# Second half of the folding pack and the projection weights loaded from ScalarE's queue

## What was changed

The second half of the folding pack and the projection weights are no longer issued by SyncE but by ScalarE, as its first two instructions, ahead of its wait for the cleared tiles and its first activation. Sizes, semaphores and readers stay. SyncE issues the first half of the pack, then the turned features of graphs 0 and 1, and then what came behind them before.

```diff
                     half = fold_at["fcwT"].start + H0 // 2 * P
-                    for columns, loaded in ((slice(0, half), sig.fold_loaded), (slice(half, fold_width), sig.fold2_loaded)):
-                        sp.dma_start(fold_sb[:, columns], fold[:, columns]).then_inc(loaded, 16)
+                    sp.dma_start(fold_sb[:, 0:half], fold[:, 0:half]).then_inc(sig.fold_loaded, 16)
                     load_turned(0)
-                    sp.dma_start(fpw_sb[:, :], fpw_in).then_inc(sig.fpw_loaded, 16)
                     load_turned(1)
                     load_neighbours(0)
                     for g in range(2, B):
@@ -797,6 +795,9 @@
                     x3_T=lambda g: copy_out(g + 1, sig.x3T_done, x3T[g % 2][:, :], bank(g, "turn_x3")[:, 0:N],
                                             sig.x3T_ready, [(sig.rows_done[3], g - 1), (sig.V3_done, g - 1)]),
                     values3=values3)
+                second_half = slice(fold_at["fcwT"].start + H0 // 2 * P, fold_width)
+                act.dma_start(fold_sb[:, second_half], fold[:, second_half]).then_inc(sig.fold2_loaded, 16)
+                act.dma_start(fpw_sb[:, :], fpw_in).then_inc(sig.fpw_loaded, 16)
                 act.wait_ge(sig.zeroed, 2)
                 nc.scalar.activation(first_use[:, :], minus_half[:, :], ACT.Exp)
                 for g, name, args in program("scalar"):
```

## What the kernel has to compute

```python
x = _layernorm(x + gnn0(x, adj))        # 8 heads, attention over neighbours
x = _layernorm(x + gnn1(x, adj))
x = _layernorm(x + gnn2(x, adj))
x = _layernorm(x + gnn3(x, adj))        # 4 heads

# gnn0
feat_proj = (feats @ fc_w + fc_b).reshape(bs, n, HEADS, dim).transpose(0, 2, 1, 3)
q = feat_proj @ q_w + q_b
k = feat_proj @ k_w + k_b
attn = softmax(leaky_relu(mask(q + swapaxes(k, -1, -2)), 0.01))
out = (attn @ feat_proj).transpose(0, 2, 1, 3).reshape(bs, n, HEADS * dim)
out = sigmoid(out @ fp_w + fp_b + feats)
```

## The kernel as it stood

| | before |
|---|---|
| time, median of 3 runs | 136.02 us (135.93 to 136.14) |
| time of the profiled execution | 135.84 us |
| its span on the slowest core (core 3) | 134.1 us |
| spans of the eight cores | 131.5 to 134.1 us |
| TensorE busy | 122.3 us (91%) |
| VectorE busy | 114.7 us (86%) |
| ScalarE busy | 92.0 us (69%) |
| GpSimd busy | 53.4 us (40%) |
| DMA | 5.49 MB |

### Profiler output for the unedited kernel

How to read it: one execution, slowest core, us unless ns; L and a number is a source line. 1 busy time by engine, 2 the same in 40 slices (tenths; PEclk the granted TensorE clock), 3 DMA queues, 4 the chain that set the end, 5 groups by cost and what they waited for, 6 DMA issues and landing times.

```text
span 134.1 us, 2700 instructions; the slowest of 8 cores (131.5 to 134.1 us)
## 1 busy us (share of the span) xinstructions
PE 122.3 (91%) x787; PEld 91.5 (68%) x787; DVE 114.7 (86%) x387; ACT 92.0 (69%) x223; POOL 53.4 (40%) x95
## 2 busy tenths in 40 slices
PE   6999999999999999999999999999998897888710
PEld 2389564679579975999898978777686754645210
DVE  6736279997999999999999989589789997999991
ACT  4002279999999889969832596765699678999300
POOL 2000408406003892095076276914341634182341
PEclk9995599999999999999999999999999999999985
DMA  4699971000000000000000000000000000001012
GB/s 128 178 287 232 329 234 45 5 0 0 2 0 5 0 0 0 7 0 2 0 5 0 0 0 0 10 0 0 0 0 0 0 5 0 0 0 39 7 39 78
DMA packets 4574, 5.49 MB, mean 41 GB/s; under 512 B 336, under 2 KB 3920, under 8 KB 4560
## 3 DMA queue, kind: packets, MB, share of 16 engines
q1 hardware_dynamic: 4560, 5.32, 13.8%
HBM read 4.79 MB, written 0.52 MB: 40 GB/s over the span
## 4 chain that ended last, share of the span: by engine, by line
PE 79%; DVE 8%; ACT 7%; issue 3%; POOLq 1%; DVEq 0%; POOL 0%; ACTq 0%
PE bank L538 22%; PE bank L525 11%; PE bank L550 6%; PE bank L577 5%; DVE Wt L960 3%; ACT Wt L725 3%; PE bank L486 3%; PE bank L650 3%; PE bank L508 3%; PE bank L622 3%; PE bank L568 3%; PE bank L594 3%; PE bank L456 3%; PE bank L559 3%; PE bank L475 2%
## 5 line engine op out<-in xcount | busy, mean ns | idle before, releaser
L725 ACT ACTIVATE Wt<-bank,minus_E,E 128x256 f32<-128x256 f32 x96 | 46.1, 578 | 0.4 <-PE bank L508 0.2
L960 DVE SCALAR_TENSOR_TENSOR Wt<-Wt,E,limit 128x256 f32<-128x256 f32 x96 | 44.3, 524 | 0.1
L538 PE MATMUL bank<-G,Wt 128*128 128x129 f32 x256 | 31.8, 276 | 0.0
L538 PEld LDWEIGHTS bank<-G,Wt 128*128 128x128 f32 x256 | 30.3, 191 | 1.6 <-issue 1.1
L525 PE MATMUL bank<-Wp,xT 128*128 128x512 f32 x32 | 16.8, 624 | 0.0
L982 DVE SCALAR_TENSOR_TENSOR zsum<-bank,rden,zsum 128x128 f32<-128x128 f32 x56 | 15.5, 343 | 0.3
L1159 POOL TENSOR_TENSOR row_R<-row_R 40x256 f32<-40x256 f32 (+1 forms) x6 | 4.7, 787 | 18.6 <-ACT row_R L697 18.6
L681 ACT COPY G<-bank 128x512 f32<-128x512 f32 x16 | 9.4, 602 | 2.1 <-PE bank L525 2.0
L508 PE MATMUL bank<-row_R,select 72*128 72x256 bf16 x48 | 9.1, 277 | 0.7 <-POOL row_R L1162 0.6
L622 PE MATMUL bank<-Wt,V 128*64 128x256 f32 x64 | 9.2, 390 | 0.2 <-DVE Wt L960 0.2
L1127 POOL TENSOR_TENSOR x_twice<-zsum,x_twice 128x256 f32<-128x256 f32 x3 | 3.1, 1030 | 14.6 <-ACT zsum L742 14.6
(11 more groups left out here) (143 smaller groups left out, 239.7 us busy)
## 6 DMA issues: line engine op xcount, KB each, us to landing
adjT<-adjT SPq DMA_DIRECT2D x4, 256.0 KB, 10.0
late_sb<-late SPq DMA_DIRECT2D x1, 833.0 KB, 12.2
rows_sb<-row_pack SPq DMA_DIRECT2D x1, 704.0 KB, 10.4
xT<-xT SPq DMA_DIRECT2D x4, 128.0 KB, 6.9
fpw_sb<-fpw SPq DMA_DIRECT2D x1, 512.0 KB, 7.1
x_in<-x SPq DMA_DIRECT2D x4, 128.0 KB, 11.3
out<-x SPq DMA_DIRECT2D x4, 128.0 KB, 1.8
fold_sb<-fold SPq DMA_DIRECT2D x1, 320.0 KB, 3.4
```

What stands on the lines that cost most here:

```text
L538: mm = pe.matmul(out_bank[:, k:k + GV], Wt[p][:, m, h, n * P:(n + 1) * P], G[p][:, m, h, :], start=m == 0, stop=m == NB - 1)
L725: nc.scalar.activation(weight_buffer[s][p][:, m, h, :], bank(g, f"spread{s}", c)[:, k * N:(k + 1) * N], ACT.Relu, scale=E[s][p][:, m, h:h ...
L960: nc.vector.scalar_tensor_tensor(out=w, in0=w, scalar=E2[s][p][:, m, h:h + 1], in1=limit[g][:, m, :], op0=ALU.add, op1=ALU.min).then_inc(s ...
```

## Forecast, written ahead of the run

The prediction took gapless TensorE work to bound the first 20 us, loads mattering only as a step's last wait. Its terms summed to 0.0 to -0.2 us on 136.02 us: 135.9 us, range 135.0 to 136.9 us.

## Timing with the edit

Change in run time: +0.6%.

| | before | after |
|---|---|---|
| time, median of 13 runs | 135.99 us (135.76 to 136.14) | 137.36 us (135.76 to 137.97) |
| profiled execution: time | 135.84 us | 136.82 us |
| its spans, fastest to slowest core | 131.5 to 134.1 us | 131.1 to 135.0 us |
| TensorE busy on the slowest core | 122.3 us | 121.3 us |

The change made the kernel slower: ratio 1.006, 95% interval 1.0036 to 1.0083. That ratio leaves out four executions of the changed kernel (137.59, 137.84, 137.89 and 137.97 us) that were counted as slow ones, although their slowest cores (135.8 to 136.2 us) took no longer than those of the others over 137.5 us (135.8 and 136.0 us). All 13 together have their median 1.0% above that before. The kernel before varies by 0.4 us from execution to execution, the changed one by 2.2 us.

A forecast was written before the change was run, and what follows sets the result against it.

The forecast's parts named there:

- TensorE starts its weight products behind products of zeros and not behind a load: Before the sixteen 2-column products at 6.54 us: zero products ran back to back, with no row showing a wait for the pack.
- moves nothing: Second half of the folding pack, read from the middle of the sixteen 2-column products: its landing was to change no time.
- the moved half: Second half of the pack, counted as 264 KB beside 512 KB on ScalarE's queue, 776 KB together.
- the later loads of SyncE: Loads left on SyncE's queue: claimed to be issued 0.86 us sooner and to have slack.
- the clock turn out either way: Slowest core: a half-speed stretch could be shorter or longer, so its clock could help or hurt; no size given.
- case for slower: At 144 KB/us, 1,552 KB land at about 11.5 us, TensorE waits 1.6 us, time about 137.6 us.
- the projection weights come earlier: Folding products at 9.71 us: weights land about 1 us earlier than about 9.2 us, taking about 0.0 to 0.2 us off.

## Looking back

### Why the prediction was wrong

- **Read rightly: TensorE starts its weight products behind products of zeros and not behind a load.** With all loads on one queue and the two halves of the pack swapped, the first half landed at 4.5 to 6.2 us and the time was 135.99 us, ratio 1.0016.
- **Missed, and the step that failed: that the landing of the pack "moves nothing".** The prediction said this of the half that was moved, since no row before shows a wait for the pack, and it put the half that stayed at nothing without asking about it. For the moved half it came true: in the profile of the changed kernel TensorE waited for it on no core. With that half and the projection weights on a queue of their own, the first half took 3.6 to 6.8 us from issue to landing instead of 2.8 to 3.8 us. TensorE's slack was the gap to the end of the zero products (5.5 to 6.5 us before). On the slowest core of the profiled execution they ended at 5.5 us, the first half landed at 7.5 us, and TensorE stood still for 2.02 us. **This late landing is the main cause of the loss** (1.4 us between the medians). A late pack without a second queue reproduces it: with all loads on SyncE's queue and the 512 KB of projection weights ahead of the pack, the kernel took 138.65 us against 135.99 us.
- **Why it is late.** One queue kept its order in these runs: the first half, the second half and the projection weights landed one after the other, at 3.5 to 4.5, 4.5 to 6.2 and 8.8 to 9.2 us. With two queues the pack shares the engines with whatever stands next in the other. With the two halves on two queues and everything else held back, both landed within 4.5 us of issue on every core; with the usual loads behind them it took 5.5 to 7.0 us on four cores. So the bytes behind the pack took turns with it. The Trainium skill, "DMA: Bandwidth & Descriptors", section "Queues, rings and completion order", states that each DMA engine goes round robin between the queue rows it has work for, a packet at a time; these landings agree.
- **Missed: the later loads of SyncE are not all issued 0.86 us sooner.** On core 7 the first neighbour matrix was, at 2.12 us instead of 3.05 us, but its issue took 1.08 us instead of 0.43 us, and the row pack was issued at 5.82 us instead of 5.30 us. The Trainium skill, "DMA: Bandwidth & Descriptors", section "Issuing engines are not separate DMA queues", says that a second issuing engine saves only issue time; here even that gain was gone by 5.8 us.
- **Why only on half of the cores.** Between 2 and 3 us the cores moved these GB/s, core 0 to 7: before 250, 178, 184, 274, 260, 187, 268, 197; after 130, 298, 130, 327, 125, 328, 318, 160. The sum of a pair of neighbours hardly changed (428 and 428 for cores 0 and 1, 447 and 453 for 4 and 5), but after the change one core of it takes 0.67 to 0.72 of it, and the other gets its pack late. The second queue is not needed for so unequal a split: with one queue and the projection weights first, cores 2 and 3 moved 315 and 147. The Trainium skill, "HBM Reference", section "Specifications (TRN2)", states that the two cores of a pair share the bandwidth of one memory, about 716 GB/s, and that each gets about half when both stream. Here the sums stay below that and the halves are not equal, so what sets the split is not shown.
- **Missed: the clock as a loss that goes with the wait.** The prediction had the clock turn out either way. With the second half of the pack alone on the second queue, a core waited 1.51 us and then ran 10.2 us at 1.2 GHz, where the longest before was 6.8 us; it ended at 136.1 us. In the profiled execution after the change the slowest core had only 6.8 us at the lower level and ended at 135.0 us. But in five of the 13 executions of the changed kernel, all among its seven longest, a core had a mean granted clock of 0.944 to 0.946; the kernel before, in 24 executions whose cores are on record, had none below 0.956. The price of the level can be read from two cores of one execution, the one with everything behind the pack held back. They started their products at 6.39 and 6.41 us and TensorE waited for no load: the one with 6.8 us at 1.2 GHz ended at 134.2 us, the one that did not fall below 2.4 GHz there ended at 131.1 us.
- **Mis-sized: the moved half.** The prediction took it at 264 KB, which is the half that stayed; it has 320 KB. ScalarE's queue held 832 KB and not 776 KB. The prediction's own working then gives about 8.9 us for the projection weights instead of 8.5 us, and about 138.4 us instead of 137.6 us for its case for slower (estimates from the rates before).
- **Half right: the projection weights come earlier, and that is worth nothing.** They were expected at 8.5 us instead of 9.2 us and landed at 7.9 to 9.5 us, against 8.8 to 9.2 us on the cores before: earlier on the four cores whose pack was in time, and later than on the same core before, by 0.1 to 0.5 us, on the other four. The four with the pack in time ended at 131.1 to 134.2 us, much as the cores before did (131.5 to 134.1 us).
- **Wrong in its mechanism, near in its number: the case for slower.** It had TensorE wait for projection weights that land at 11.5 us, and 137.6 us. The measured 137.36 us came near it through another load, by luck.
- **Why the spread grew.** In the executions of the kernel before whose cores are on record (one of 150.78 us left out), the slowest core ended at 133.8 to 134.3 us. After the change it was anything from 134.0 to 136.2 us, by how late its pack was and what the clock then did. A single execution can still show 135.76 us.

What stays open: what splits the bandwidth within a pair, whether the wait brings about the longer time at the lower clock, and how the 1.4 us divide between the two. Where the time at the lower clock was the same, 3.4 us, cores with the pack at 6.4 us ended 1.0 to 1.6 us later than those before.

### What to carry to other kernels

Before loads are spread over two queues, ask which load the kernel waits for first, and what will then share the engines with it: here one queue kept its first load ahead of the rest, and two did not. Work out the slack of the loads that stay as well as of those that move, on each core, and hold the other loads' bytes against it. Where the start is hidden behind filler work, the slack ends with the filler, or earlier where another engine has steps to do on the load: here a landing at 6 us cost nearly nothing, one at 6.4 us about 1 us of that core's span, and one at 7.5 us 2 us of standstill.

### What the runs showed of the hardware

- Two neighbouring cores moved 428 to 478 GB/s together between 2 and 3 us in the kernel before and after, but not in equal parts. In the rows of cores 4 and 5, before and then after, the last column has the GB/s:

```profile
2.00:3.00 1.00, 1.00 (x4) 0.44 (x3) 0.88 (x8) 0.00 (x1) 0.00 (x0) 1.00 0.85 260
2.00:3.00 1.00, 1.00 (x4) 0.44 (x3) 0.88 (x8) 0.00 (x1) 0.00 (x0) 1.00 0.70 187
```

```profile
2.00:3.00 1.00, 1.00 (x4) 0.44 (x3) 0.88 (x8) 0.94 (x1) 0.00 (x0) 1.00 0.55 125
2.00:3.00 1.00, 1.00 (x4) 0.45 (x3) 0.88 (x8) 0.93 (x1) 0.00 (x0) 1.00 1.02 328
```

- The split does not go by the number of queues alone. With one queue it was 1.2 to 1 up to 2.1 to 1 (315 to 147, the projection weights first). With two it was from even (233 to 232, the first half of the pack cut over both queues) up to 3.2 to 1 (265 to 84, the projection weights alone on ScalarE's queue), where the sums fell to between 328 and 415 GB/s.
- With two queues in use both halves of the pack landed within 0.3 us of each other on seven of the eight cores of the changed kernel (6.8 and 7.0 us after issue on core 7), although one queue's half was smaller (264 against 320 KB).
- The granted clock fell on nearly every core in the stretch with the sixteen 2-column products (each head's weights with its query and key vectors) or after it, but not on all: in the run with everything behind the pack held back core 6 showed 1.00 up to 22 us, with its 2-column products at 6.54 us where core 0, which spent 6.8 us at 0.50, had them at 6.51 us. Core 6:

```profile
9.00:11.00 2.00, 1.97 (x13) 1.42 (x12) 1.64 (x7) 0.00 (x1) 0.00 (x0) 1.00 0.99 249
11.00:14.00 3.00, 3.00 (x18) 2.13 (x18) 2.10 (x8) 1.92 (x6) 1.38 (x2) 1.00 1.07 230
14.00:18.00 4.00, 4.00 (x20) 2.54 (x20) 3.17 (x9) 3.27 (x7) 0.56 (x3) 1.00 0.88 266
```
